# Grouped value products and whole projection tiles between the scores of two attention layers

### What does this kernel compute?

```python
# first layer (L0)
q, k, v = Wq @ query, Wk @ context, Wv @ context         # 256x256 weights, 256x512 inputs
attn = softmax(q.T @ k * scale)                          # per head, 512x512
out = attn @ v.T
return Wo @ out + bo + query
# third layer (L2): same scores, but mean and variance of the values
mean, ex2 = attn @ v, attn @ (v * v)
std = sqrt(relu(ex2 - mean * mean))
return (masked_instance_norm(x) * std + mean) * mask
```

### Which lines change?

The round is counted in single scores: `v` runs from 0 to 63, an S at even and an E at odd places. A table `VISITS` says after which score TensorE leaves the scores and for what. Value products come in groups (O O in the first layer, O O O O in the third, both four units), projection tiles whole, in one visit. Visits lie behind scores 3, 6, 11, 14, and so on, so runs of three and five scores alternate; the third layer has no visits at 54 and 62. The second maxima m1 move from unit 1 to unit 9. There are eight probability buffers in place of six (first layer) and five (third), one oT in place of two with a semaphore for each half, and the order of the transfers on SyncE is changed.

```diff
+    WEIGHS = UNITS if l2 else UNITS // 2
-    NP = 5 if l2 else 6
+    NP = 8
-    PIECES = [((1,), "m1", 0), ((2, 4), "q0", 2), ((6, 8), "k0", 2), ((10, 12), "q1", 2), ((14, 16), "k1", 2), ((18,), "m0", 1),
-              ((20, 21), "v0", 1), ((23, 24), "v1", 1)]
-    if not l2:
-        PIECES += [((26, 27), "y0", -1), ((29, 30), "y1", -1)]
+    LAG = 4 if l2 else 2
+    if l2:
+        VISITS = {3: "O O O O", 6: "q0", 11: "O O O O", 14: "k0", 19: "m1 O O O O", 22: "q1", 27: "O O O O", 30: "k1",
+                  35: "m0 O O O O", 38: "v0", 43: "O O O O", 46: "v1", 51: "O O O O", 59: "O O O O"}
+    else:
+        VISITS = {3: "O O", 6: "q0", 11: "O O", 14: "k0", 19: "m1 O O", 22: "q1", 27: "O O", 30: "k1",
+                  35: "m0 O O", 38: "v0", 43: "O O", 46: "v1", 51: "O O", 54: "y0", 59: "O O", 62: "y1"}
...
-        oT = [sb(f"oT{i}", [P, OG, NT]) for i in range(2)]
+        oT = sb("oT", [P, OG, NT])
...
             for n in range(-1, BATCHES + 1):
                 stack(n + 1, 1)
+                o_rows_out(n - 1, 1)
                 if not l2:
                     finish(n - 2)
                     residual(n - 1)
-                o_rows_out(n - 1, 1)
-                maxima_out(n, 1)
                 sums_in(n - 1)
+                rows_in(n - 1)
+                part("q0", n + 2)
+                if l2:
+                    part("k0", n + 2)
+                    reciprocals(n - 1)
+                    maxima_out(n, 1)
+                else:
+                    maxima_out(n, 1)
+                    reciprocals(n - 1)
+                load_x(n + 3)
                 maxima_in(n, 1)
...
-                for u in range(UNITS):
-                    if exists(n + 1):
-                        score(n + 1, u)
-                    if exists(n):
-                        score_turned(n, u)
-                    for at, what, m in pieces_of(n):
-                        for part, after in enumerate(at):
-                            if after == u:
-                                piece(what, m, part, len(at))
-                    k = UNITS * n + u
-                    if l2 and 0 <= k - 2 < LAST:
-                        weigh_two((k - 2) // UNITS, (k - 2) % UNITS)
-                    if not l2 and u % 2 == 1 and 0 <= k - 3 < LAST:
-                        weigh_four((k - 3) // UNITS, (k - 3) % UNITS // 2)
+                for v in range(2 * UNITS):
+                    if v % 2 == 0 and exists(n + 1):
+                        score(n + 1, v // 2)
+                    if v % 2 == 1 and exists(n):
+                        score_turned(n, v // 2)
+                    for at, what, m, part, of in visits_of(n):
+                        if at == v:
+                            if what != "O":
+                                piece(what, m, part, of)
+                            elif l2:
+                                weigh_two(m, part)
+                            else:
+                                weigh_four(m, part)
...
-                    if exists(n - 1) and u == (6 if l2 else 7):
+                    if exists(n - 1) and u == 7:
                         dve.wait_ge(compact_in, 16 * n)
                         dve.reciprocal(compact[:, 1, :], compact[:, 0, :]).then_inc(inverted, 1)
```

More of the change, by code:

```diff
@@ L772, in pair_layer @@
     RING = 3
-    NP = 5 if l2 else 6
+    NP = 8
     OG = 8 if l2 else 4
     LAST = BATCHES * UNITS
-    PIECES = [((1,), "m1", 0), ((2, 4), "q0", 2), ((6, 8), "k0", 2), ((10, 12), "q1", 2), ((14, 16), "k1", 2), ((18,), "m0", 1),
-              ((20, 21), "v0", 1), ((23, 24), "v1", 1)]
-    if not l2:
-        PIECES += [((26, 27), "y0", -1), ((29, 30), "y1", -1)]
+    LAG = 4 if l2 else 2
[5 more added lines that the diff above has]
+                  35: "m0 O O", 38: "v0", 43: "O O", 46: "v1", 51: "O O", 54: "y0", 59: "O O", 62: "y1"}
+    AHEAD = {"q": 2, "k": 2, "v": 1, "m0": 1, "m1": 0, "y": -1}
     FIRST = ["q0", "k0", "q1", "k1"]
@@ L787, in exists, with visits_of @@
         return 0 <= b < BATCHES
+    def visits_of(n):
+        weighs = 0
+        for at, names in VISITS.items():
+            for name in names.split():
+                if name == "O":
+                    k = WEIGHS * n + weighs - LAG
+                    weighs += 1
+                    if 0 <= k < WEIGHS * BATCHES:
+                        yield at, "O", k // WEIGHS, k % WEIGHS, 1
+                else:
+                    what = name[:2]
+                    m = n + (AHEAD[what] if what in AHEAD else AHEAD[what[0]])
+                    if exists(m):
+                        yield at, what, m, "ab".index(name[2]) if name[2:] else 0, 2 if name[2:] else 1
     def pieces_of(n):
-        return [(at, what, n + d) for at, what, d in PIECES if exists(n + d)]
+        return [(at, what, m) for at, what, m, part, of in visits_of(n) if what != "O" and part == of - 1]
     piece_no, count = {}, 0
@@ L869, in pair_layer @@
         scored2, expd, weighed, o_moved = (sem(n) for n in ("scored2", "expd", "weighed", "o_moved"))
-        o_out, gathered, compact_in, inverted, rec_out, rinv_in, att_in, normed = (
-            sem(n) for n in ("o_out", "gathered", "compact_in", "inverted", "rec_out", "rinv_in", "att_in", "normed"))
+        o_out = [sem(f"o_out{i}") for i in range(2)]
+        gathered, compact_in, inverted, rec_out, rinv_in, att_in, normed = (
+            sem(n) for n in ("gathered", "compact_in", "inverted", "rec_out", "rinv_in", "att_in", "normed"))
         res_in, y_raw, y_put, stored = (sem(n) for n in ("res_in", "y_raw", "y_put", "stored"))
@@ L889, in pair_layer @@
         STACKS = 6 if l2 else 4
-        O_OUTS = 4
         RINVS = 2 if l2 else 4
@@ L980, in o_rows_out @@
                         for s in range(2):
-                            sp.dma_start(o_scr[:, 4 * half:4 * half + 4, s, :], oT[b % 2][64 * s:64 * s + 32, 4 * half:4 * half + 4, :]).then_inc(o_out, 16)
+                            sp.dma_start(o_scr[:, 4 * half:4 * half + 4, s, :], oT[64 * s:64 * s + 32, 4 * half:4 * half + 4, :]).then_inc(o_out[half], 16)
                     else:
                         for g in (2 * half, 2 * half + 1):
-                            sp.dma_start(o_scr[:, g, :], oT[b % 2][:, g, :]).then_inc(o_out, 16)
+                            sp.dma_start(o_scr[:, g, :], oT[:, g, :]).then_inc(o_out[half], 16)
             def sums_in(b):
@@ L988, in sums_in @@
                     if l2:
-                        sp.dma_start(sum_scr.rearrange("(r s) n -> s r n", s=2), oT[b % 2][32:P:64, :, :]).then_inc(gathered, 16)
+                        sp.dma_start(sum_scr.rearrange("(r s) n -> s r n", s=2), oT[32:P:64, :, :]).then_inc(gathered, 16)
                         sp.wait_ge(gathered, 16 * (b + 1))
@@ L992, in sums_in @@
                     else:
-                        sp.wait_ge(o_out, 16 * O_OUTS * (b + 1))
+                        for half in range(2):
+                            sp.wait_ge(o_out[half], 32 * (b + 1))
                         view = o_scr.rearrange("(j e) g n -> e j (g n)", e=32)[D].rearrange("j (c f) -> j c f", f=HEADS * NT // P)
@@ L1088, in _ @@
                 part("k1", n + 2)
+                o_rows_out(n, 0)
                 maxima_out(n + 1, 0)
-                o_rows_out(n, 0)
                 maxima_in(n + 1, 0)
@@ L1239, in unload @@
                 act.wait_ge(weighed, UNITS * b + UNITS // OG * (g + 1))
[L1240 to L1244, removed]
+                if b and g % (OG // 2) == 0:
+                    act.wait_ge(o_out[g // (OG // 2)], 32 * b)
+                    if l2 and g == 0:
+                        act.wait_ge(gathered, 16 * b)
+                act.activation(oT[:, g, :], O[:, :], ACT.Copy).then_inc(o_moved, 1)
             for n, raw, w in (("q", raw_wq, wq), ("k", raw_wk, wk)):
@@ L1258, in _ @@
             for n in range(-1, BATCHES + 1):
-                for u in range(UNITS):
-                    k = UNITS * n + u
-                    if exists(n):
+                for v in range(2 * UNITS):
+                    u, k = v // 2, UNITS * n + v // 2
+                    if v % 2 == 1 and exists(n):
                         act.wait_ge(scored2, k + 1)
@@ L1264, in _ @@
                         act.activation(pT[:, k % NP, :, :], ring[ring_at["E", n, u] % RING][:, :, :], ACT.Exp, scale=SCALE).then_inc(expd, 1)
[L1265 to L1269, removed]
+                    for at, what, m, part, of in visits_of(n):
+                        if at == v and what == "O" and (part + 1) % (WEIGHS // OG) == 0:
+                            unload(m, part // (WEIGHS // OG))
+                        if at == v and what != "O" and part == of - 1 and not (l2 and what[0] == "v"):
                             piece(what, m)
-                        if at[-1] == u - 2 and l2 and what[0] == "v":
+                        if at == v - 3 and l2 and what[0] == "v" and part == of - 1:
                             piece(what, m)
+                    if v % 2 == 0:
+                        continue
```

(6 more changed lines are left out.)

### Where does the old version spend its time?

One profiled execution on the slowest core, in us unless ns is written; L12 is line 12 of the kernel. 1 busy time (PEld: TensorE's weight loads), 2 busy tenths in 40 slices (PEclk: granted clock), 3 DMA queues, 4 the chain that ended last, 5 costly groups with the idle time before them and its releaser, 6 DMA issues. The chain is left out here.

```text
span 4321.5 us, 57423 instructions
## 1 busy us (share of the span) xinstructions
PE 3861.6 (89%) x19776; PEld 2656.9 (61%) x19776; DVE 2251.0 (52%) x4724; ACT 1626.1 (38%) x3017; POOL 790.3 (18%) x441
## 2 busy tenths in 40 slices
PE   7899859999899997969999899997969999838996
PEld 2333238888688885858888688885832323236663
DVE  6666445555655555445555555555446666323331
ACT  3666623332332323223322333323215666713342
POOL 2122121111211102211111211102221332220000
PEclk8999979999899998979999899998979999969998
DMA  7556231100111101031100111001054556246663
GB/s 203 155 164 177 83 105 45 44 22 27 42 44 44 44 5 52 29 101 45 43 22 27 42 44 44 31 18 52 29 162 130 174 159 167 76 138 153 164 158 95
DMA packets 258936, 362.82 MB, mean 84 GB/s; under 512 B 29200, under 2 KB 139184, under 8 KB 258240
## 3 DMA queue, kind: packets, MB, share of 16 engines
q1 hardware_dynamic: 239200, 341.96, 27.9%
q10 hardware_dynamic: 19584, 18.88, 1.3%
HBM read 255.59 MB, written 105.17 MB: 83 GB/s over the span
## 5 line engine op out<-in xcount | busy, mean ns | idle before, releaser
L1348 DVE TENSOR_REDUCE l_nmax<-l_R 128x2 f32<-128x1024 f32 x512 | 617.9, 1222 | 357.4 <-PE l_R L1142 357.1
L1855 ACT ACTIVATE l_probs<-l_S,l_nmax 128x257 f32<-128x257 f32 x512 | 244.4, 477 | 1064.1 <-DVE l_nmax L1962 1064.1
L1264 ACT ACTIVATE l_pT<-l_R 128x1024 f32<-128x1024 f32 x512 | 520.9, 1026 | 324.5 <-PE l_R L1153 319.3
L1142 PEld LDWEIGHTS l_R<-l_ks,l_qs 48*128 48x128 f32 (+1 forms) x1024 | 99.4, 193 | 404.7 <-issue 276.9
L1962 DVE TENSOR_REDUCE l_nmax<-l_S 128x1 f32<-128x257 f32 x512 | 214.3, 419 | 244.7 <-PE l_S L1785 241.7
L1785 PE MATMUL l_S<-l_k,l_q 128*128 128x257 f32 x1024 | 305.8, 380 | 4.0 <-DVE l_q L1944 4.0
L1447 PE MATMUL l_G<-l_wv_hi,l_ctx_hi 128*128 128x256 f32 x1024 | 300.7, 294 | 0.0
L1142 PE MATMUL l_R<-l_ks,l_qs 48*128 48x512 f32 (+1 forms) x1024 | 260.1, 512 | 37.0 <-DMA l_ks<-l_parts 21.9
L1448 PE MATMUL l_G<-l_wv_lo,l_ctx_hi 128*128 128x256 f32 x1024 | 284.2, 277 | 0.0
L1449 PE MATMUL l_G<-l_wv_hi,l_ctx_lo 128*128 128x256 f32 x1024 | 284.0, 277 | 0.0
L1184 PE MATMUL l_O<-l_pT,l_vb 128*33 128x512 f32 x1024 | 271.0, 607 | 7.9 <-ACT l_oT L1244 2.9
(11 more groups left out here) (208 smaller groups left out, 8137.0 us busy)
## 6 DMA issues: line engine op xcount, KB each, us to landing
l_parts<-l_hi SPq DMA_DIRECT2D x128, 256.0 KB, 2.5
l_qs<-l_parts SPq DMA_DIRECT2D x64, 384.0 KB
l_ks<-l_parts SPq DMA_DIRECT2D x64, 384.0 KB
l_parts<-l_lo SPq DMA_DIRECT2D x64, 256.0 KB, 3.1
l_o_rows<-l_oT SPq DMA_DIRECT2D x64, 256.0 KB, 7.4
l_raw_wk<-in_L_xattn_wk_dram SPq DMA_DIRECT2D x32, 512.0 KB
l_raw_wv<-in_L_xattn_wv_dram SPq DMA_DIRECT2D x32, 512.0 KB, 7.1
l_raw_wq<-in_L_xattn_wq_dram SPq DMA_DIRECT2D x32, 512.0 KB
```

The costliest lines, as they stand in the source:

```text
L1142: mm = pe.matmul(bank[:, s, :], qs[b % 2][r, hp, qt * P:(qt + 1) * P], ks[b % 2][r, hp, :], start=True, stop=True, tile_position=(64 * s, 0))
L1264: act.activation(pT[:, k % NP, :, :], ring[ring_at["E", n, u] % RING][:, :, :], ACT.Exp, scale=SCALE).then_inc(expd, 1)
L1348: dve.tensor_reduce(nmax[:, hp // 4, hp % 4, :, qt], ring[ring_at["S", n + 1, u] % RING][:, :, :], AX.X, ALU.max, negate=True)\
L1855: act.activation(probs[:, s % 4, :], S[s % 2][:, 0:KEYS], ACT.Exp, bias=nmax[:, s % 4:s % 4 + 1], accum_out=rsum[:, s % 4:s % 4 + 1]).then ...
```

### How fast was the old version?

| | |
|---|---|
| time before, median of 3 | 4343.99 us (4343.27 to 4345.12) |
| profiled execution, its own time | 4323.29 us |
| its span | 4321.5 us |
| PE busy over the span | 3861.6 us (89%) |
| DVE busy over the span | 2251.0 us (52%) |
| ACT busy over the span | 1626.1 us (38%) |
| first layer, 156 to 204 us: PE, DVE, ACT busy of 48 us | 43.76, 30.64, 31.14 us |
| third layer, 3404 to 3452 us: PE, DVE, ACT busy of 48 us | 46.59, 32.54, 33.14 us |
| granted TensorE clock, same two stretches | 1.00, 1.00 |

### What happened to the run time?

Slower: a run takes 2.0% more time than it did.

The changed kernel takes 4427.85 us, median of four runs (4408.41 to 4433.44), against 4343.63 us before: a ratio of 1.0197 (95% interval 1.0168 to 1.0225), slower by 84 us. The profiled executions have spans of 4429.3 and 4321.5 us. From its first to its last score the first layer went from 504.3 to 526.7 us (+22.4), the third from 575.1 to 653.3 us (+78.1); the remaining 7.3 us of the difference lie outside the scores and were not followed up.

What follows compares the result with a forecast made beforehand. It took TensorE to bound the rounds in both layers. Net +1.4 us a first-layer round and +5.3 us a third-layer round made some +40 us over seven full rounds, taken as +28: 4372 us, between 4318 and 4422.

Steps and rivals of the forecast that it cites:

- the mechanism it named: Both layers: in bursts of five or eight scores TensorE stops for the ring of three PSUM banks.
- its sum for the third layer's round: Third layer, per round: bank stops 8.6 us, less 2 for joined products and 1.3 for split maxima: +5.3 us.
- Its own sum: Both layers, seven full rounds: some +40 us, taken as +28 because the joined slots could give more.
- The stops of the runs: Fifth score of five waits 0.8 us for the second's reduction; eights 1.9 us late; 6.4 and 8.6 us a round.
- The half clock: Third layer: no clock loss counted; a low clock is named only behind the first layer's stop, in the rival.
- The wait for the split maxima: Both layers: TensorE's 1.27 us wait each round goes, as the second maxima leave the projection behind them; 1.3 us off.
- The joined products: Both layers: 0.1 us estimated for each joined product, half sure; 1.5 us a round in the first layer, 2 in the third.
- The first layer: First layer, per round: 6.4 us of bank stops less 1.5, 1.3 and 2.2: +1.4 us.
- the stop behind VectorE's reciprocal: First layer: the 2.24 us stop should shorten as sums are sent earlier; 2.2 us a round taken off.
- The way to the other side: Joined products gain 3 to 4 us a round, first layer's stop vanishes: 4315 us; chance of over 0.2% faster 0.28.

### Why was the prediction wrong?

It said slower, and the mechanism it named is the main cause; it gave 4372 us where 4428 were measured, 28 us more than before against 84. The step that failed is its sum for the third layer's round: it counted the stops of TensorE but no loss of clock behind them, which costs some 5 us a round. Its own sum came to 40 us, from which it took off 12 for a larger gain of the joined products; that gain came, and the half clock took it back.

**The main cause.** Three PSUM banks hold scores. After the change TensorE issues three, five or eight scores between its other products, and from the fourth on it must wait until VectorE (1.22 us a reduction) or ScalarE (1.02 us an exponential pass) has read a bank. With TensorE's old order put back in the changed kernel the time was 4324 us (0.997 of before); with other products after every third score in the third layer alone it was 4338 us (1.0008). Both take away about the whole loss, and leave the new buffers and transfers as they are.

**The stops of the runs: the size was right, the wait was not.** The prediction had the fifth score of a run of five stop for 0.8 us, until the reduction of the second has freed its bank. In the trace the fourth stops, for 0.64 to 0.80 us, until ScalarE's exponential has freed the bank of the first; in one such run it starts 0.69 us after the score (3442.53 to 3443.22), behind the moving out of a projection tile, and takes 1.02 us. The fifth score then came 2.09 us after the start of the run, where 2.1 was forecast, as the reduction of the second ends at about that time too: that the size fits is partly luck. In a run of eight the waits are those for reductions, 1.4 to 1.5 us in all against 1.9. In a third-layer round the idle time in such runs, the stop at the square roots left out, is 6.6 us; 8.6 were forecast.

**The half clock: left out of the sum.** The prediction counted no loss of clock in the third layer, whose middle rounds had run at 1.00. The stops brought it to half twice a round, behind the stop of 2.32 us at the square roots and behind the two runs of eight, around which TensorE was idle for about 2.7 of 13 us and no single stop was longer than 0.85 us. These are 10.2 us of a round of 78.7 at half clock, so by estimate some 5 us lost. With squares in place of the square roots, which need no table load, that stop fell to 0.64 us and its spell went; with the runs of eight broken into runs of three and five, theirs went. The round fell from 78.7 to 75.1 us either way. The Trainium skill (TensorE: Matmul & The Clock Gate, section A second HAM failure mode: psum-queue depth-cycling) tells of a kernel in which frequent short idles between groups of products made the clock alternate between its two levels. The trace agrees: the clock went between 0.50 and 1.00, with stops under a microsecond ahead of the second spell.

**The wait for the split maxima: did not go.** The prediction took off 1.3 us a round in each layer, as m1, the transpose of the second maxima, left its place before a projection. But VectorE does the split only after the next reduction, which needs a score behind the value products, and the next projection comes three scores on. In the third layer two waits of 1.03 and 1.04 us took the place of one of 1.27: +0.8 us.

**The stop at the square roots: not seen.** ScalarE's two table loads and two roots take about 3.9 us in which it reads no bank. Before, they cost TensorE 1.04 us a round, as other products filled much of that time; in a run of five scores they cost 2.32 us: +1.3 us.

**The joined products: gain under-sized.** 2 us a round was taken for the third layer; it is about 4. Four value products take 3.56 us in place of 3.9, a whole tile 1.92 in place of 2.12, and a full-clock round with other products after every third score has 62.0 us of busy TensorE where there were 66.5. The half clock gave it all back in the changed kernel: 67.2 us.

**The third layer's sum.** Forecast 8.6 - 2 - 1.3 = +5.3 us a round. Found: stops +6.6, square roots +1.3, maxima +0.8, half clock +5, joined products -4: 9.7, against a measured +9.5. On top, the last full round has no q and k tiles, so that up to its v tiles runs of eight stand between its value groups, and a stop of 6.48 us in one of them; it took 86.1 us where 61.8 were.

**The first layer.** Forecast +1.4 us a round: the five middle rounds went from 62.1 to 63.6 us on average. That this fits is luck: the terms were wrong and cancelled. The wait for split maxima, one of 1.27 us, became two of 0.66 to 1.05; the stop behind VectorE's reciprocal, which the prediction took off whole, still took 1.22 to 2.07 us in four of these five rounds (1.21 to 2.24 before); and the mean clock of these rounds fell from 0.98 to 0.95. The joined products paid for part of it. The other 15 of the layer's 22.4 us lie in its first and last rounds and before them, where one wait for the maxima from DRAM took 3.7 us; the rest was not taken apart. The layer varies, too: in the three other kernels that had its new order unchanged, the five rounds took 62.2 to 63.6 us on average and the layer 515 to 526.

**The way to the other side**, joined products at a full gain of 3 to 4 us a round, was partly true: the gain shows where the runs of scores fit the banks. No run had such an order in both layers, so a kernel faster by it is not shown.

What stays open: why the changed kernel with TensorE's old order is 0.3% faster than the kernel before. The five middle rounds of the first layer add up to 299 us there and 310 us before, but the layer as a whole shows no gain in the profiles.

### What carries over to other kernels?

When products of one kind are joined, count the longest run of the other kind that this leaves, and compare it with the buffers behind it and the time of the engine that empties them: with three banks, runs of three cost almost nothing here, runs of five 0.6 to 0.8 us, runs of eight 1.4 to 1.5 us. Follow the banks of both reading engines, as either can be the late one. Price each stop twice, as idle time and as the clock that it may take from the products behind it. A fixed foreign task on the emptying engine, such as a table load, weighs more in a run than between other products (2.32 us here against 1.04).

### What did the runs show of the hardware?

A score that follows another in a run starts 0.24 us behind it (3413.38 to 3413.62), the second after another kind of product 0.34 us behind the first (3399.46 to 3399.80); both read two row halves. The Trainium skill (TensorEngine Tiling, section Key Properties) says that a change of tiling mode drains TensorE, while tiles of one mode load and multiply side by side; the joined products above, 0.09 us cheaper per value product and 0.2 us per tile, agree with it in sign.

In the third layer the granted clock fell behind a single stop of 2.32 us, and also behind a stretch of stops of at most 0.85 us; before the change, with stops up to 1.27 us and 66.5 of 69.2 us busy, it stayed at 1.00 in this layer's middle rounds. The length of a stop alone does not settle it: with other products after every third score, a stop of 2.70 us left the clock at 1.00 and one of 2.35 us was followed by half clock.
